# Layer 1 of a two-layer cross-attention kernel: the last iteration gets its own order of steps

**Profiler page.** How to read it: one execution, slowest core, us unless ns; L and a number is a source line. 1 busy time by engine, 2 the same in 40 slices (tenths; PEclk the granted TensorE clock), 3 DMA queues, 4 the chain that set the end, 5 groups by cost and what they waited for, 6 DMA issues and landing times.

```text
span 1696.9 us, 26516 instructions
## 1 busy us (share of the span) xinstructions
PE 1597.2 (94%) x8810; PEld 1370.8 (81%) x8810; DVE 1163.2 (69%) x2017; ACT 842.2 (50%) x2154; POOL 656.1 (39%) x443
## 2 busy tenths in 40 slices
PE   4799999999999997988999999999999999999977
PEld 3688888888887886767888888898888988888854
DVE  7678787888878786775655556555565556665577
ACT  4646565565656554324445444454445444454432
POOL 3434344443434324843333242332424333242323
PEclk9899999999999998988999999999999999999977
DMA  5101011110101002011011111101111010111001
GB/s 188 38 13 51 25 37 37 37 37 25 49 25 37 25 14 68 13 53 39 27 53 37 42 40 39 53 28 51 40 39 52 26 53 30 49 40 39 25 1 50
DMA packets 27139, 68.92 MB, mean 41 GB/s; under 512 B 4224, under 2 KB 9920, under 8 KB 27104
## 3 DMA queue, kind: packets, MB, share of 16 engines
q1 hardware_dynamic: 26816, 68.29, 12.0%
q10 hardware_dynamic: 288, 0.20, 0.0%
HBM read 66.37 MB, written 2.10 MB: 40 GB/s over the span
## 4 chain that ended last, share of the span: by engine, by line
PE 53%; DVE 3%; POOL 3%; ACT 1%; issue 0%; DVEq 0%
PE ring L918 21%; PE ring L933 11%; PE ring L945 10%; PE ring L1018 2%; PE scores L971 2%; PE turned L999 2%; PE ring L1189 1%; PE ring L1020 1%; PE scores L973 1%; PE ring L1211 0%; PE ring L1264 0%; POOL prod L1880 0%; DVE xT_lo L1309 0%; POOL PVO L1885 0%; DVE prod L1350 0%
## 5 line engine op out<-in xcount | busy, mean ns | idle before, releaser
L711 ACT ACTIVATE probs<-probs,nmax 128x128 f32<-128x128 f32 x512 | 199.5, 391 | 344.4 <-DVE nmax L1450 344.3
L1790 POOL TENSOR_TENSOR probs<-probs,rsum 128x512 f32<-128x512 f32 x128 | 133.2, 1040 | 567.6 <-DVE rsum L1460 453.8
L945 PE MATMUL ring<-wO_hi,PVO 128*128 128x512 f32 x1024 | 326.5, 392 | 0.0
L945 PEld LDWEIGHTS ring<-wO_hi,PVO 128*128 128x128 f32 x1024 | 192.3, 188 | 43.6 <-DVE PVO L1390 2.8
L1466 DVE TENSOR_TENSOR xs<-ring,xs 128x512 f32<-128x512 f32 x256 | 170.3, 685 | 62.7 <-PE ring L945 61.3
L945 PE MATMUL ring<-wO_lo,PVO 128*128 128x512 f32 x512 | 199.5, 390 | 0.0
L933 PE MATMUL ring<-wKV_hi,cT_hi 128*128 128x256 f32 x512 | 149.7, 292 | 0.0
L933 PE MATMUL ring<-wKV_hi,cT_lo 128*128 128x256 f32 x512 | 145.5, 284 | 0.0
L933 PE MATMUL ring<-wKV_lo,cT_hi 128*128 128x256 f32 x512 | 145.3, 284 | 0.0
L971 PE MATMUL scores<-KT,QT_hi 128*128 128x256 f32 x512 | 129.9, 331 | 15.8 <-DVE QT_lo L1419 8.4
L1779 POOL TENSOR_TENSOR wO_lo<-raw,wO_hi 128x1024 fp32r<-128x1024 f32 x33 | 79.0, 2393 | 150.2 <-ACT wO_hi L655 150.2
(11 more groups left out here) (260 smaller groups left out, 4234.4 us busy)
## 6 DMA issues: line engine op xcount, KB each, us to landing
raw<-in_stream SPq DMA_DIRECT2D x111, 512.0 KB, 3.2
xs<-in_x SPq DMA_DIRECT2D x2, 1024.0 KB, 9.3
table<-in_position_bias SPq DMA_DIRECT2D x32, 64.0 KB, 1.7
out<-xs SPq DMA_DIRECT2D x8, 256.0 KB, 2.1
rot<-in_ctx_t SPq DMA_DIRECT2D x1, 512.0 KB, 7.8
prod<-in_ctx_t SPq DMA_DIRECT2D x1, 512.0 KB, 8.6
neg<-in_ctx_t SPq DMA_DIRECT2D x1, 512.0 KB, 9.1
raw<-in_ctx_t SPq DMA_DIRECT2D x1, 512.0 KB, 9.9
```

What stands on the lines that cost most here:

```text
L711: ins = act.activation(p, p, ACT.Exp, bias=nmax[:, u, t:t + 1], accum_out=ssum[:, u, t:t + 1])
L945: mm = pe.matmul(bank[:], OT[a][:, h, b * S:(b + 1) * S], W["O"][e][:, h * D:(h + 1) * D], start=(h == 0 and k == 0), stop=(h == 1 and k = ...
L1790: pool.tensor_tensor(p, p, rsum[:, u, :].rearrange("p (b a) -> p b a", a=1).to_broadcast([128, 4, S]), ALU.mult).then_inc(p_ready, 1)
```

**Starting point.**

| what | us |
|---|---|
| time before, median of 3 runs | 1699.92 |
| lowest and highest run | 1698.54, 1703.05 |
| the profiled execution, its own time | 1698.68 |
| span of its trace | 1696.9 |
| TensorE busy in the span | 1597.2 (94%) |
| VectorE, ScalarE, GpSimd busy | 1163.2 (69%), 842.2 (50%), 656.1 (39%) |

**Reference program.**

```python
x = _rmsnorm(hidden_states, ln_weight)
h_q = (x @ w_q.T).reshape(b, lq, H, DH)
h_k = (key_value_states @ w_k.T).reshape(b, lk, H, DH)
h_v = (key_value_states @ w_v.T).reshape(b, lk, H, DH)
score = jnp.einsum('bqhd,bkhd->bhqk', h_q, h_k)
score = score + position_bias[None]
m = attention_mask[:, None]
score = jnp.where(m, score, -jnp.inf)
score = jax.nn.softmax(score, axis=-1)
score = jnp.where(m, score, 0.0)
attn = jnp.einsum('bhqk,bkhd->bqhd', score, h_v).reshape(b, lq, H * DH)
out = attn @ w_out.T
return hidden_states + out
```

**Patch.**

`steps` gets two branches for the last iteration. The first head's scores and transposes now have the second head's keys (K) and queries (Q) between them, where the values (V) stood. The second head's scores now have the first unit of V between them; the other three follow the second scores, then the first head's PV, and only then the second head's transposes, its PV and the output projection. The weights of the output projection (O0) are converted before the first head's transposes and no longer between the two units of K. The positions of units in the ring and in the counts of the semaphores come from a list of their own for the last iteration (`last_units`). `first_rows` of the last block comes one addition earlier. The other fifteen iterations keep their order, and no operation is added or left out.

```diff
@@ -135,8 +135,8 @@
         self.ring_base = ring_base
         self.items = ["QA", "O0", "KV", "QB"]
         self.early = ["QA", "QB", "KV"]
-        self.units = [e for j in range(heads) for e in self.steps(j, False) if e[0] in ("K", "Q", "V", "O", "PV")]
-        self.high = [e for e in self.units if e[0] != "O"]
+        self.units, self.last_units = ([e for j in range(heads) for e in self.steps(j, last)
+                                        if e[0] in ("K", "Q", "V", "O", "PV")] for last in (False, True))
         self.loop_ring = ring_base + len(self.first)
         self.ring_end = self.loop_ring + len(self.units) * iters - len(self.first)
         self.soft_base = soft_base
@@ -148,7 +148,6 @@
 
     def steps(self, j, last):
         k, q = [("K", j + 1, u) for u in range(2)], [("Q", j + 1, u) for u in range(2)]
-        k_next, q_next = ([], []) if last else (self.first[:2], self.first[2:])
         v = [("V", 0, n) for n in range(self.v_units)]
         s, m, e, n = ([[(kind, j, u)] for u in range(2)] for kind in "SMEN")
         t = [("T", j, u) for u in range(2)]
@@ -157,16 +156,19 @@
         item = {n: [] if last and n[0] != "O" else [("I", n, 0)] for n in self.items}
         c = [] if last and j == 1 else [("C", 1 - j, u) for u in range(2)]
         first, second = s[0] + m[0] + e[0] + n[0] + m[1], s[1] + e[1] + n[1] + c
+        if last and j == 0:
+            return (first + k[:1] + second + k[1:] + item["O0"] + t[:1] + q[:1] + t[1:] + q[1:])
+        if last:
+            return first + v[:1] + second + v[1:] + pv[0] + t[:1] + t[1:] + pv[1] + o[0]
         if j == 0:
             return (first + v[:1] + second + v[1:2] + t[:1] + v[2:3] + t[1:] + item["QA"] + v[3:] + k[:1] + item["O0"]
                     + k[1:] + pv[0][:2] + q[:1] + pv[0][2:] + q[1:])
+        k_next, q_next = self.first[:2], self.first[2:]
         return (first + k_next[:1] + second + k_next[1:] + t[:1] + q_next[:1] + t[1:] + item["KV"] + pv[1][:2] + q_next[1:]
                 + pv[1][2:] + item["QB"] + o[0])
 
     def ring(self, i, unit, back=0):
-        k = self.units.index(unit)
-        if isinstance(i, int) and i == self.iters - 1:
-            k -= len([n for n in self.units[:k] if n in self.first])
+        k = (self.last_units if isinstance(i, int) and i == self.iters - 1 else self.units).index(unit)
         return (i - back) * len(self.units) + (self.loop_ring + k + 1)
 
     def bank(self, unit):
@@ -447,10 +449,9 @@
                 return base + layer.first.index(unit) + 1
             if layer is L0:
                 return layer.count(i, ("K", "Q", "PV"), unit, len(layer.first))
-            order = layer.high
-            k = order.index(unit)
-            if isinstance(i, int) and i == layer.iters - 1:
-                k -= len([n for n in order[:k] if n in layer.first])
+            closing = isinstance(i, int) and i == layer.iters - 1
+            order = [t for t in layer.units if t[0] != "O"]
+            k = [t for t in (layer.last_units if closing else layer.units) if t[0] != "O"].index(unit)
             return i * len(order) + (base + len(layer.first) + k + 1)
 
         HI_L1 = len(L0.first) + L0.total(("K", "Q", "PV"))
@@ -1494,7 +1495,7 @@
                         elif unit[0] == "O":
                             final = layer.kind(i) == "end" if layer is L0 else last
                             stage = 1 if layer is L0 else 3
-                            if final and unit[2] == B - 1:
+                            if final and unit[2] == (B - 1 if layer is L0 else B - 2):
                                 first_rows(stage)
                             add_output(layer, i, unit)
                             if final:
```

**Predicted.** TensorE was taken to bound the kernel and to be what the last iteration's end waits for. From 1699.92 us, a gain of 9.7 - 3.5 - 0.8 = 5.4 us gave 1694.5 us, range 1691.5 to 1697.5 us.

**After the run.** New time over old: 0.9952, so close to no change.

The changed kernel takes 1691.34 us (median of 4 runs, 1690.19 to 1692.23) beside 1699.48 us before (median of 4 runs now; the 1699.92 us from which the prediction counts is that of the first 3); the ratio is 0.9952, interval 0.9937 to 0.9967. It is 8.1 us faster, by that interval 5.6 to 10.7 us.

A forecast was written before the change was run, and what follows sets the result against it.

The forecast's parts named there:

- main term: Layer 1's last iteration, up to the first output matmul: 9.7 us are no work, which the change fills.
- Waits and clock that were there before: Second head, last iteration of layer 1: TensorE waits 7.0 us; transposes and PV lose 2.7 us by the lower clock.
- New waits: Behind the last V 0.5 us, at the second head's PV 2.3 us, at the first output 0.7 us: 3.5 us given back.
- A clock that dips again: TensorE's granted clock falls again in the changed kernel, which gives back about 0.8 us.
- The earlier first rows: Last block's first rows, one addition earlier: save nothing, since VectorE has the same work until rows 2 and 3.
- The way to a slower kernel: New idle stretch drops the clock for all 48 output projection matmuls, about 1704 us; slower by over 0.3%: chance 0.04.

**Why the prediction was right in its main term and too small in its sum.**

The kernel took 1691.34 us (1692.17 us in six later runs). 1694.5 us was predicted, with a range from 1691.5 to 1697.5 us, so the median of the first four runs lies just below the range and that of the later six inside it. The gain was 8.1 us (6.9 us in the later runs), not 5.4 us.

**The main cause.** In the last iteration of layer 1 nothing stood between the second head's scores and its transposes, and TensorE waited 7.0 us there for the softmax of the other engines, 2.0 us for masked scores and 5.0 us for normalised probabilities. The change puts V there. That brings the first output matmul from 41.5 to 35.2 us after the iteration's first scores, 6.3 us. With this order alone, and the first rows of the last block where they were, the kernel took 1695.4 us beside 1699.3 us, 3.8 us less. The rest of the gain, 3.2 us, comes when the first rows are made earlier on top of this order. Alone, in the kernel before, the earlier rows gave 1699.0 us beside 1699.3 us, which can't be told from nothing.

**Waits and clock that were there before: about right in sum, wrong in part.** The prediction put 9.7 us of the stretch down as no work, 7.0 us of waits and 2.7 us of a lower clock. The changed kernel needs 35.2 us there, nearly all at full clock, with 3.0 us of waits, so 32.2 us are work and 9.3 us were not: 2.3 us beside the waits. But these were no cost of their own. With TensorE's waits filled by matmuls of no use the granted clock stayed at 1.00, and the first output matmul came only 0.85 us earlier; the time was 1699.1 us beside 1699.3 us. The second transposes began 37.2 us after the first scores at 0.50 as at 1.00, when GpSimd's probabilities came; and PV at full clock waited 0.6 us for VectorE. Where TensorE itself sets the pace, the clock does cost: with the first unit of V moved behind the second scores, a wait of 2.0 us came back, the scores and V after it took 1.6 us more at the lower level, and the output projection began 3.85 us later.

**New waits: right.** 3.5 us were predicted behind the last V, at the second head's PV and at the first output (0.5, 2.3 and 0.7 us); 0.6, 1.9 and 0.5 us were measured, 3.0 us.

**A clock that dips again: a little small.** 0.8 us were allowed for. The dip came at the start of the output projection (granted clock 0.66 from 1622 to 1626 us) and took 1.3 us: the lead is 6.3 us at the first output matmul and 5.0 us at the last. There the sum still holds, 9.3 - 3.0 - 1.3 = 5.0 us where 9.7 - 3.5 - 0.8 = 5.4 us was predicted; the last two terms were each 0.5 us off and cancel, which is luck.

**The earlier first rows: the step that failed.** The prediction said that they save nothing, because VectorE has the same work until rows 2 and 3 (counted from 0). They were worth 3.2 us on top of the new order: 1692.2 us with them, 1695.4 us without (on two chips, where the kernel before took 1699.0 and 1699.3 us). VectorE's work is the same, but how long it takes depends on what GpSimd does beside it. In the kernel before, GpSimd adds the first two rows to x while VectorE makes the next two:

```profile
1640.16 2.73 POOL L1860 TENSOR_TENSOR xs<-xs,probs 128x512 f32<-128x512 f32 x2 [7.58 <-DVE probs L1340]
...
1641.66 1.97 DVE L1340 TENSOR_SCALAR rows<-xs,mv,rstd 128x512 f32<-128x512 f32 x2
```

Two rows take 1.97 us there, and 0.99 us in the changed kernel, where GpSimd's additions have moved forward with the first rows and end as the next two begin. With the first rows late but GpSimd held back until these two rows were made, they took 0.99 us as well, and the kernel 1692.3 us, as fast as the changed one. So it was GpSimd's addition beside them that cost 1.0 us. The page "SBUF — State Buffer" of the Trainium skill, section "SBUF: two separate sides", says that VectorE in a mode with two ports and GpSimd share one pair of ports, which the one that starts first holds for its whole instruction. The traces fit it: in the three profiles where GpSimd's additions had over 1.2 us still to run when the two rows began, they took 1.97 or 1.98 us, and in the other five 0.99 us. That VectorE was in such a mode here no run shows.

**TensorE's clock behind it.** The 1.0 us grew to some 3 us in time. In these profiles the last block's first product begins at the lower clock, after TensorE's waits for the rows. Its 12 matmuls start 0.43 us apart until the clock rises, and 0.23 us apart then, as in the changed kernel:

```profile
1644.03 0.63 PE L1212 MATMUL ring<-xT_hi,wQA_hi 128*64 128x512 f32 x1
1644.45 0.63 PE L1212 MATMUL ring<-xT_lo,wQA_hi 128*64 128x512 f32 x1
...
1645.28 0.40 PE L1212 MATMUL ring<-xT_hi,wQA_hi 128*64 128x512 f32 x1
1645.52 0.40 PE L1212 MATMUL ring<-xT_lo,wQA_hi 128*64 128x512 f32 x1
```

Windows over this product, the kernel before first and the changed kernel below it:

```profile
1646.70:1651.80 5.10, 5.04 (x14) 2.78 (x15) 2.79 (x12) 0.69 (x2) 0.00 (x0) 0.54 0.00 2
```

```profile
1641.40:1646.10 4.70, 4.70 (x15) 2.60 (x15) 2.77 (x11) 0.69 (x2) 0.00 (x0) 0.59 0.01 2
```

With the order alone the clock was 0.50 over it, and the changed kernel won 0.8 us there. From the start of the next product on the two run in step for 28.3 us. Then the changed kernel wins 0.4 us in two matmuls at the rise of the clock, and 1.0 us in a later group of four that begins at full clock and not at the lower one (the changed kernel first, the order alone below it), and gives 0.4 us of this back:

```profile
1681.70 2.75 PE L1265 MATMUL ring<-lnw,neg 128*128 128x512 f32 x4 [2.52 <-DVE neg L1753]
```

```profile
1685.65 3.78 PE L1265 MATMUL ring<-lnw,neg 128*128 128x512 f32 x4 [2.52 <-DVE neg L1753]
```

So of the 2.9 us between these two profiles 1.0 us lie ahead of the first product, 0.8 us in it and 1.1 us behind it. With the earlier rows in the kernel before, the clock was 0.50 over the first product too, and 0.2 us of the 1.0 us was left at the end. The page "TensorE: Matmul & The Clock Gate" of the Trainium skill, section "What's actually happening", has two states of 1.2 and 2.4 GHz that follow how busy TensorE has lately been. The 0.43 us at a granted clock of 0.50 and the 0.23 us at 1.00 agree with two such levels.

**The way to a slower kernel** that was named, a clock that stays low for the whole output projection, was not taken: it was back at 1.00 from 1626 us on.

**What stays open.** What is won ahead of the last block doesn't reach the end one to one: in their profiles, of 5.3 us at the transposes of rows 2 and 3 the order alone kept 4.3 us, and the changed kernel made 7.2 us of 6.0 us. Each kernel has one profile or two, so how often the clock rises early or late there isn't known. That the rest of the 3 us is the clock is read from these profiles; it was not separated by a run. Some of the difference between 8.1 and 6.9 us is the scatter of the medians.

**What to carry to other kernels.**

When a pipelined loop ends, the last iteration loses the work of the next one that filled its waits; work of its own that isn't urgent (here V) can be kept back for that place, and TensorE's waits there are the price to look up. Fill a wait with needed work: filling it only to keep the clock up gained nothing here. Before a move between VectorE and GpSimd is called free, look for pairs that take longer than the same pair elsewhere in the trace, as 1.97 us against 0.99 us here, and at what the other engine does beside them. A microsecond won ahead of a stretch with a changing clock may be worth 0.2 or 3 us at the end, as here, so it is best priced by a run.

**What the hardware showed.**

A wait of 1.96 us between otherwise full stretches dropped TensorE's granted clock in one kernel and not in another. With the first V behind the second scores, the first matmul after it already ran at the lower level (scores of 256 columns 0.52 to 0.55 us each against 0.34 us before the wait). In the kernel before, the scores after the same wait still took 0.33 to 0.35 us, and the clock fell in the waits behind them:

```profile
1605.01 0.55 PE L972 MATMUL scores<-KT,QT_hi 128*128 128x256 f32 x1 [1.96 <-DVE probs L1449]
```

```profile
1616.17 0.35 PE L971 MATMUL scores<-KT,QT_hi 128*128 128x256 f32 x1 [1.96 <-DVE probs L1448]
```

Two rows of 128 x 512 on VectorE cost 0.99 us, and 1.97 us where a GpSimd addition of the same size was running when they began. GpSimd's pair of additions took 2.73 us where it began beside such a row, and 2.51 us where none of these rows ran beside it, though VectorE was busy with statistics and subtractions.
